# One TensorE order for another inside the attention chunks of a cross-attention and mixture-of-experts kernel

## The edit

The four score products of a chunk are issued in a row, into four banks: `bank_s` for the first pair and a second two-bank tile, `bank_o`, made of the banks of values (and transposes) and of the output, for the second pair. The second pair therefore waits for the copies out of those two banks, `vbd_ready` and `t_ready`, in place of the first pair's exponentials. TensorE's order in a chunk becomes scores, keys, queries, output of the chunk before, values, and then all four weighings; in chunk 0, where `transpose_h(1)`, the bias product and the queries stand in place of keys and queries, these follow all four scores as well. ScalarE and VectorE do their four exponentials and caps together, near the head of the chunk, and ScalarE takes the values of the last chunk in the chunk before it. The output projection of chunk 6 is a plain fp32 product (8 products) and no longer one in parts (12), so its rounding and its rest go. The bias product uses another bank.

```diff
--- before.py
+++ after.py
@@ -36,7 +36,7 @@
 XB = ((0,), (1,), (2, 3), (4, 5), (6,), (7,))
 XB_OF = {c: n for n, cs in enumerate(XB) for c in cs}
 DELTA_IN = {2: 0, 3: 1, 4: 2, 5: 3, 6: 4, 7: 5}
-OUT_PARTS = range(2, NCH - 1)
+OUT_PARTS = range(2, NCH - 2)
 STATS_IN = {1: (3, 4), 3: (5,)}
 C_BQ, C_BK, C_BV, C_BD, C_BS, C_RS = 0, KT, 2 * KT, 3 * KT, 3 * KT + PM, 3 * KT + PM + 1
 C_N = C_RS + 1
@@ -145,10 +145,11 @@
         dl, e2 = sb("dl", [P, TPG]), sb("e2", [P, TPG])
         s12, r1, r2 = sb("s12", [P, TPG]), sb("r1", [P, TPG]), sb("r2", [P, TPG])
 
-        low = [es.enter_context(nc.psum_tensor(f"bank{n}", [P, 512], f32)) for n in range(3)]
+        low = [es.enter_context(nc.psum_tensor(f"bank{n}", [P, 512], f32)) for n in (1, 2)]
         b_rows = es.enter_context(nc.psum_tensor("bank_s", [P, 1024], f32))
-        high = [es.enter_context(nc.psum_tensor(f"bank{n}", [P, 512], f32)) for n in range(5, 8)]
-        banks = [*low, b_rows[:, 0:512], b_rows[:, 512:1024], *high]
+        high = [es.enter_context(nc.psum_tensor(f"bank{n}", [P, 512], f32)) for n in (5, 6)]
+        b_next = es.enter_context(nc.psum_tensor("bank_o", [P, 1024], f32))
+        banks = [b_next[:, 512:1024], *low, b_rows[:, 0:512], b_rows[:, 512:1024], *high, b_next[:, 0:512]]
         b_t, b_q, b_k, b_s, b_pv, b_den, b_o = (banks[0], banks[1], banks[2], banks[3:5], banks[5],
                                                 banks[6], banks[7])
         b_q0 = (banks[6], banks[5])
@@ -171,7 +172,7 @@
             return b_t if c else b_q
 
         def b_th(c):
-            return b_t if c < 2 else b_q
+            return (b_t, b_den)[c] if c < 2 else b_q
 
         def b_t2(c):
             return b_gt if c % 2 else b_sg
@@ -374,13 +375,16 @@
 
             def scores(c, b0):
 
-                if b0:
-                    pe.wait_ge(e_ready, BPC * c + b0)
+                if b0 and c:
+                    pe.wait_ge(vbd_ready, c + 1)
+                    if c > 1:
+                        pe.wait_ge(t_ready, c - 1)
+                rows_of = (b_rows, b_next)[b0 // 2]
                 for b in (b0, b0 + 1):
                     for hf in range(KT):
                         for r in range(2):
-                            rows, o = slice(64 * r, 64 * r + 64), b % 2 * 256 + hf * P
-                            done = matmul(b_s[r][:, o:o + P],
+                            rows, o = slice(64 * r, 64 * r + 64), 512 * r + b % 2 * 256 + hf * P
+                            done = matmul(rows_of[:, o:o + P],
                                           kt_sb[c % 2][rows, hf, b, :, :].rearrange("p r s -> p (r s)"),
                                           qbd[rows, c % 2, hf, :, b * S:(b + 1) * S])
                 done.then_inc(s_psum, 1)
@@ -393,8 +397,6 @@
                                vbd[:, c % 2, b, hf * PPH + j, :, :], p_sb[:, b, hf, j, :])
 
             def denominators(c):
-                if c == 0:
-                    pe.wait_ge(bias_ready, 1)
                 for hf in range(KT):
                     for j in range(PPH):
                         done = matmul(b_den[32 * j:32 * j + 32, 0:CH], ones_bd[:, hf, :],
@@ -429,6 +431,7 @@
                     pe.wait_ge(q0_ready, 2)
                     pe.wait_ge(k0_ready, 2)
                 scores(c, 0)
+                scores(c, 2)
                 if c == 0:
                     transpose_h(1)
                     pe.wait_ge(attn_w_in, 16 * 2)
@@ -440,10 +443,7 @@
                 else:
                     transpose_h2(0)
                     transpose_h2(1)
-                scores(c, 2)
-                pe.wait_ge(vbd_ready, c + 1)
-                weigh(c, 0)
-                weigh(c, 1)
+                pe.wait_ge(e_ready, BPC * (c + 1))
                 if c:
                     project_out(c - 1)
                 if nxt:
@@ -451,7 +451,12 @@
                         pe.wait_ge(w_hi_ready, 3)
                         pe.wait_ge(w_rest, 1)
                     values(c + 1)
-                else:
+                pe.wait_ge(vbd_ready, c + 1)
+                if c == 0:
+                    pe.wait_ge(bias_ready, 1)
+                weigh(c, 0)
+                weigh(c, 1)
+                if not nxt:
                     shared_and_gates(0)
                 weigh(c, 2)
                 weigh(c, 3)
@@ -464,7 +469,7 @@
             def bias_through_wo():
 
                 for k in range(KT):
-                    done = matmul(b_den[:, 0:H], vec_sb[:, C_BV + k:C_BV + k + 1].broadcast_to([P, P]),
+                    done = matmul(b_pv[:, 0:H], vec_sb[:, C_BV + k:C_BV + k + 1].broadcast_to([P, P]),
                                   wo_sb[:, k, :], k == 0, k == KT - 1)
                 done.then_inc(bias_psum, 1)
 
@@ -704,40 +709,40 @@
                 act.wait_ge(s_psum, BPC // 2 * c + b // 2 + 1)
                 if b > 1:
                     act.wait_ge(p_ready, BPC * c + b - 1)
-                src = b_rows[:, :].rearrange("p (r b h q) -> p b r h q", r=2, b=2, h=KT)
+                src = (b_rows, b_next)[b // 2][:, :].rearrange("p (r b h q) -> p b r h q", r=2, b=2, h=KT)
                 nc.scalar.activation(e_sb[:, b % 2, :].rearrange("p (h r q) -> p r h q", h=KT, r=2),
                                      src[:, b % 2], ACT.Exp, scale=SCORE_SCALE).then_inc(e_ready, 1)
 
             def attend(c):
                 nxt = c < NCH - 1
                 exp(c, 0)
+                exp(c, 1)
+                if c - 1 in OUT_PARTS:
+                    round_ctxn(c - 1)
+                exp(c, 2)
+                exp(c, 3)
                 if c == 0:
                     take_ht(1)
-                exp(c, 1)
-                if not nxt:
-                    take_v(c)
-                if c - 1 in OUT_PARTS:
-                    round_ctxn(c - 1)
+                if c == OUT_PARTS[0]:
+                    nc.scalar.activation(wo_hi, wo_sb[:, :, :], ACT.Copy).then_inc(wo_hi_ready, 1)
                 if nxt:
                     take_k(c + 1)
                 else:
                     take_h2t(0)
                     take_h2t(1)
-                if c == OUT_PARTS[0]:
-                    nc.scalar.activation(wo_hi, wo_sb[:, :, :], ACT.Copy).then_inc(wo_hi_ready, 1)
                 if c < NCH - 2:
                     normalise(c + 2)
-                exp(c, 2)
-                exp(c, 3)
                 if nxt:
                     take_q(c + 1, (c + 1) % 2)
+                if c == NCH - 2:
+                    normalise2(0)
+                    take_v(c + 1)
                 if c - 1 in DELTA_IN:
                     square_y(DELTA_IN[c - 1])
                 if c < NCH - 2:
                     take_v(c + 1)
                     take_ht(c + 2)
                 elif nxt:
-                    normalise2(0)
                     normalise2(1)
                 else:
                     normalise2(2)
@@ -974,9 +979,15 @@
             def attend(c):
                 last = c == NCH - 1
                 cap(c, 0)
+                cap(c, 1)
                 if c == 0:
                     round_projection(wk_hi, wk_sb)
-                cap(c, 1)
+                if c - 1 in OUT_PARTS:
+                    dve.wait_ge(ctxn_hi_ready, c - OUT_PARTS[0])
+                    V.tensor_tensor(ctxn_lo, ctxn[:, :, :], ctxn_hi.bitcast(f32),
+                                    ALU.subtract).then_inc(ctxn_lo_ready, 1)
+                cap(c, 2)
+                cap(c, 3)
                 if c == 0:
                     round_projection(wq_hi, wq_sb)
                     rest_of_projection(1, wk_hi, wk_lo, wk_sb)
@@ -984,10 +995,6 @@
                     bias_of_out()
                     round_projection(wv_hi, wv_sb)
                     round_ctx(2)
-                if c - 1 in OUT_PARTS:
-                    dve.wait_ge(ctxn_hi_ready, c - OUT_PARTS[0])
-                    V.tensor_tensor(ctxn_lo, ctxn[:, :, :], ctxn_hi.bitcast(f32),
-                                    ALU.subtract).then_inc(ctxn_lo_ready, 1)
                 if last:
                     split_h2t(0)
                     split_h2t(1)
@@ -999,15 +1006,12 @@
                     stats_x(n)
                 if 0 < c < 3:
                     round_weights(c)
-                cap(c, 2)
-                cap(c, 3)
                 if 0 < c < NCH - 2:
                     round_ctx(c + 2)
                 if last:
                     add_delta(DELTA_IN[c])
                 if c:
                     take_delta(c - 1)
-                if c:
                     delta_stats(c - 1)
                 divide(c)
                 if last:
@@ -1015,7 +1019,7 @@
 
             def bias_of_out():
                 dve.wait_ge(bias_psum, 1)
-                V.tensor_tensor(wobv_sb[:, :], b_den[:, 0:H], bo_sb, ALU.add).then_inc(bias_ready, 1)
+                V.tensor_tensor(wobv_sb[:, :], b_pv[:, 0:H], bo_sb, ALU.add).then_inc(bias_ready, 1)
 
             def split_h2t(c):
```

## What the kernel has to compute

```python
# B=32, S=64, H=256, NH=16 heads of HD=16, 8 experts of 64, top 2
def xattn(hs, ctx, mask):            # hs = layernorm(x)
    q, k, v = hs @ Wq.T + bq, ctx @ Wk.T + bk, ctx @ Wv.T + bv     # then split by heads
    scores = einsum('bhsd,bhtd->bhst', q, k) / 4
    scores = clip(where(mask, scores, -10000.0), -50.0, 50.0)
    probs = softmax(scores)
    delta = einsum('bhst,bhtd->bhsd', probs, v) @ Wo.T + bo
    delta = clip(residual_scale, 0, 0.3) * delta
    return layernorm(delta) * ln_gamma + ln_beta
def ffn(h):                          # h = layernorm(x)
    rw, sel = top_k(softmax(h @ gate_w.T), 2);  combine = normalised rw, by expert
    h1 = gelu(einsum('td,ebd->teb', h, wd) + bd) * combine
    return einsum('teb,edb->td', h1, wu) + combine @ bu + gelu(h @ ws_d.T + bs_d) @ ws_u.T + bs_u
x = x + xattn(layernorm(x), ctx_2048, mask)
out = x + ffn(layernorm(x))
```

## Where the time went without the edit

| what | value |
|---|---|
| device time, median of 3 runs | 167.17 us (167.1 to 168.12) |
| the profiled execution: its own time, its span | 167.27 us, 165.4 us |
| TensorE busy | 159.3 us, 96% |
| VectorE busy | 134.4 us, 81% |
| ScalarE busy | 126.3 us, 76% |
| GpSimd busy | 76.5 us, 46% |
| chain that ended last, TensorE's share | 94% |
| exponentials on ScalarE (L708), 32 of them | 599 ns each |
| granted TensorE clock, mean | 1.00 |

### Profiler output for the unedited kernel

How to read it: one execution, slowest core, us unless ns; L and a number is a source line. 1 busy time by engine, 2 the same in 40 slices (tenths; PEclk the granted TensorE clock), 3 DMA queues, 4 the chain that set the end, 5 groups by cost and what they waited for, 6 DMA issues and landing times.

```text
span 165.4 us, 4468 instructions
## 1 busy us (share of the span) xinstructions
PE 159.3 (96%) x1714; PEld 134.4 (81%) x1714; DVE 134.4 (81%) x387; ACT 126.3 (76%) x263; POOL 76.5 (46%) x124
## 2 busy tenths in 40 slices
PE   7999999999999999999999699999999999999992
PEld 5887879888799799897997568769887987797791
DVE  0858849989899999999996799899976963795663
ACT  3187988869889889899999999679487958735710
POOL 2453295784581783884806544616260740024000
PEclk9999999999999999999999999999999999999999
DMA  5999530020020020000000000000030011003003
GB/s 168 379 311 364 203 131 0 2 67 0 8 61 4 0 67 0 4 0 6 0 6 0 4 0 0 0 4 0 2 127 4 0 64 63 0 4 116 12 0 127
DMA packets 7220, 9.55 MB, mean 58 GB/s; under 512 B 672, under 2 KB 5152, under 8 KB 7200
## 3 DMA queue, kind: packets, MB, share of 16 engines
q1 hardware_dynamic: 6704, 8.69, 15.8%
q10 hardware_dynamic: 496, 0.59, 1.1%
HBM read 7.18 MB, written 2.10 MB: 56 GB/s over the span
## 4 chain that ended last, share of the span: by engine, by line
PE 94%; DVE 2%; ACT 1%; issue 1%
PE bank L294 48%; PE bank_s L294 24%; PE bank L557 13%; PE bank L306 3%; PE bank L481 2%; PE bank L544 1%; PE bank L547 1%; PE bank L500 1%; DVE gc_hi L989 1%; PE bank_s L557 1%; PE bank L507 1%; ACT vbd L698 1%; DVE y_sb L1080 0%; DVE y_sb L1085 0%; ACT gc_hi L751 0%
## 5 line engine op out<-in xcount | busy, mean ns | idle before, releaser
L708 ACT ACTIVATE e_sb<-bank_s 128x512 f32<-128x512 f32 x32 | 17.5, 599 | 3.5 <-PE bank_s L294 3.5
L905 DVE TENSOR_SCALAR p_sb<-e_sb,e_cap 128x512 f32<-128x512 f32 x32 | 18.4, 610 | 0.8 <-ACT e_sb L708 0.7
L799 ACT ACTIVATE g_sb<-bank_s,const_sb 128x512 f32<-128x512 f32 x16 | 10.9, 685 | 6.2 <-PE bank_s L294 6.1
L557 PE MATMUL bank<-wup_hi,gc_hi 128*128 128x256 f32 x60 | 15.0, 288 | 0.0
L668 ACT ACTIVATE qbd<-bank,bq_place,const_sb 128x256 f32<-128x256 f32 x30 | 14.7, 590 | 0.2 <-PE bank L294 0.2
L557 PE MATMUL bank<-wup_lo,gc_hi 128*128 128x256 f32 x60 | 14.7, 281 | 0.0
L1207 POOL TENSOR_TENSOR ctx_lo<-ctx_sb,ctx_hi 128x512 fp32r<-128x512 f32 x6 | 7.7, 1280 | 12.3 <-DVE ctx_hi L892 9.1
L698 ACT ACTIVATE vbd<-bank 64x256 f32<-64x256 f32 x32 | 12.2, 380 | 1.6 <-PE bank L294 1.3
L294 PE MATMUL bank_s<-h2t_hi,wdn_hi 128*128 128x512 f32 x32 | 13.4, 417 | 0.0
L1091 DVE TENSOR_TENSOR g_sb<-g_sb,bank 128x512 f32<-128x512 f32 x10 | 6.4, 684 | 7.9 <-PE bank_s L294 4.5
L294 PE MATMUL bank_s<-h2t_hi,wdn_lo 128*128 128x512 f32 x32 | 12.6, 394 | 0.0
(11 more groups left out here) (185 smaller groups left out, 515.0 us busy)
## 6 DMA issues: line engine op xcount, KB each, us to landing
ctx_sb<-in_ctx_t SPq DMA_DIRECT2D x8, 256.0 KB, 2.7
out_y<-y_sb SPq DMA_DIRECT2D x7, 256.0 KB, 2.2
x_sb<-in_x SPq DMA_DIRECT2D x1, 1024.0 KB, 6.0
x_sb<-in_x SPq DMA_DIRECT2D x1, 512.0 KB, 6.3
wdn_sb<-in_wdn SPq DMA_DIRECT2D x1, 512.0 KB, 6.3
wup_sb<-in_wup SPq DMA_DIRECT2D x1, 512.0 KB, 7.1
bgb_sb<-in_rows_bgb SPq DMA_DIRECT2D x1, 384.0 KB, 5.3
x_sb<-in_x ACTq DMA_DIRECT2D x1, 256.0 KB, 3.6
```

Of the source, the lines that this page charges most:

```text
L557: return nc.tensor.matmul(o, w, m, start=False, stop=last, skip_group_check=True)
L708: nc.scalar.activation(e_sb[:, b % 2, :].rearrange("p (h r q) -> p r h q", h=KT, r=2), src[:, b % 2], ACT.Exp, scale=SCORE_SCALE).then_inc ...
L799: nc.scalar.activation(g_sb[:, m, :], b_d[m % 2][:, :], ACT.Gelu, bias=vec_sb[:, C_BD + m:C_BD + m + 1]).then_inc(g_ready, 1)
L905: V.tensor_scalar(p_sb[:, b, :, :, :].rearrange("p h j s -> p (h j s)"), e_sb[:, b % 2, :], e_cap[:, bass.ds(c * BPC + b, 1)], E_LO, ALU.m ...
```

## Expected

TensorE was taken to bound the kernel. Terms of -0.7 us (chunks 3 to 6), +0.7 (chunk 0) and 0 (last chunk) summed to 0: likeliest 167.2 us, 8 in 10 within 165.8 to 169.0.

## On the chip

Run time went up by 1.6%.

The kernel became slower: 170.69 us median of 4 executions (169.23 to 172.78) against 167.13 us. The ratio is 1.016, with a 95% interval of 1.012 to 1.020; it compares fast executions alone and leaves out the one of 172.78 us, which the median counts. Timed once more later, the same kernel took 171.9 us (median of 6) against 167.22: 1.026, 1.022 to 1.031. By these ratios it is 2.7 and 4.4 us slower, by the medians 3.6 and 4.7, and why the two timings differ is part of the explanation.

A forecast was written before the change was run, and what follows sets the result against it.

The forecast's parts named there:

- the last chunk's term: Last chunk: the 1.29 us wait goes, plain products add 0.3 us, output starts 1 us sooner: 0, give or take 0.5.
- The start of the output: Last chunk: the output of chunk 6 was to start 1 us sooner, though TensorE now waits for all four exponentials.
- The plain output: Last chunk: eight plain products take 1.97 us where twelve rounded ones take 1.67, +0.3 us; the 1.29 us wait goes.
- The term of chunks 3 to 6: TensorE, chunks 3 to 6: two switches between plain fp32 and hi/lo products where there were four, -0.7 us in all.
- strongest way to slower: Middle chunks: second scores wait for the value copy; ScalarE's loop could set 11.2 us per chunk, ending at 169.5 us.
- the cost of a switch: TensorE: about 0.09 us for each switch between plain fp32 and hi/lo products; chunks 1 and 2 keep four.
- Chunk 0, +0.7 us: Chunk 0: queries wait 0.6 to 0.7 us for ScalarE's copy of the transposed rows, now behind all four exponentials.

## Afterwards

### Why the prediction was wrong

The forecast was no change, 167.2 us, from three terms: -0.7 us in chunks 3 to 6 (fewer switches on TensorE), +0.7 us in chunk 0 (the queries behind a later copy), and 0, give or take 0.5, in the last chunk. Measured: 170.69 us, ratio 1.016 (1.012 to 1.020), and 1.026 (1.022 to 1.031) when timed again.

**The main cause is the last chunk.** TensorE issues the scores and the transposes, and then waits 2.41 us for the fourth exponential, since the output of chunk 6 overwrites the bank in which the last scores lie; behind that wait its granted clock is 0.55 in the 3.49 us of the output, that is mostly at 1.2 GHz and no longer at 2.4. With the last chunk's order put back alone, and all else of the change kept, the kernel took 166.67 us, a ratio of 0.996 (0.994 to 0.998) to the kernel before: the loss is gone. So it is shown that the order of the last chunk is the loss. That was measured beside the first timing; of the larger loss in the second, some 1.1 us lies in chunk 5 (+1.77 us there against +0.68) and not in the last chunk.

**The step that failed was the last chunk's term, "the output starts 1 us sooner and more work follows it: 0, give or take 0.5".** It measured +2.48 us in the first trace and +4.56 in the second. The first trace, start by start, gives: output 0.23 us sooner; the output itself 1.92 us longer, 1.60 of it the clock; two weighings that now stand behind it 0.71, 0.13 of it the clock; the rest of the chunk 0.08. So the clock is some 1.7 us of the 2.48, and without it the term would still have been about +0.75, since the output started too late. The parts:

- The clock, which the sum did not have at all. Filling the wait with five products that compute nothing left the output's start where it was (6.42 us behind the chunk's first scores, against 6.40) and took the kernel from 171.9 to 169.47 us: the fall of the clock costs 2.4 us there. (Even so that kernel stays 2.25 us behind the one before.) In the first trace it was about 1.7 us (the output in 3.49 us, where at clock 1.00 it took 1.82). With two weighings moved ahead of the wait, six executions of ten had a mean clock of 0.998 or more and took 167.2 to 168.0 us, four had 0.987 to 0.989 and took 168.7 to 169.1, 1.55 us more. The Trainium skill, "TensorE: Matmul & The Clock Gate", Part 1, gives the two levels, 1.2 GHz after idleness and 2.4 GHz when busy; the granted clocks of 0.50 and 1.00 here agree.
- The start of the output. It came 5.49 us behind the chunk's first scores where it was 5.72 before, 0.2 us sooner and not 1. I had the exponentials close up behind one another. In the trace the fourth waited 0.80 us, since the two buffers were full and VectorE's second cap took 1.40 us beside an addition of 1.47 us on GpSimd, where undisturbed it takes 0.49. Without those 0.80 us the output would have started 1.0 us sooner, as forecast (an estimate: 5.49 - 0.80 against 5.72). In the second trace it started 6.40 us behind, 0.7 later than before.
- The plain output, put at +0.3 us for its products. Alone, in the kernel before, it gave 166.83 us, 0.997 (0.995 to 0.999): a small gain, since its rounding and its 1.29 us wait went; in its trace the last chunk took 9.39 us up to the logits and not 10.14. That was not the fault.

**The term of chunks 3 to 6, -0.7 us, failed too**: they measured +0.35 us together in the first trace and +1.20 in the second (chunk 5 alone +0.68 and +1.77). In these four TensorE should have had no waits. In the first trace it had 0.38 us for the rest of the divided context in chunk 3, and in chunk 5 the same wait, 0.41 us (1.44 in the second trace), and 0.32 for the copied values. In chunks 4 and 6, which gained 0.20 us each, the trace lists no wait, but the output starts 0.35 and 0.36 us behind the last query product (0.66 and 0.69 in chunks 3 and 5) where the usual step is 0.11. The prediction had named that loop (ScalarE and VectorE hardly faster than TensorE) as its strongest way to slower, at 169.5 us, and gave it too little weight; but its waits came in two chunks, with short delays in the other two, and by VectorE's subtraction more than by the value copy. In chunk 5 that subtraction was no slower than before (1.79 us against 1.77); TensorE now comes to the output earlier and meets it. With the last chunk's order back, these losses were still there (chunk 5 at 11.57 us), covered by what chunks 1 and 2 and the plain output gained. That kernel's 166.67 us is beside 166.83 for the kernel before with the plain output alone: in chunks 0 to 6 the new order wins and loses about the same.

**Chunks 1 and 2 gained 0.53 and 0.56 us, where the forecast had nothing.** I had taken the cost of a switch for one between hi/lo and plain products, at 0.09 us. The rows show the array's tile shape. Chunk 1 of the kernel before, its two sets of scores (64x128) apart, and what follows each:

```profile
23.28 1.16 PE L294 MATMUL bank_s<-qbd,g_sb 64*128 64x128 f32 x16
24.37 0.38 PE L294 MATMUL bank<-ctx_hi,wk_hi 128*128 128x256 f32 x1
...
27.38 1.16 PE L294 MATMUL bank_s<-qbd,g_sb 64*128 64x128 f32 x16
28.47 0.65 PE L294 MATMUL bank<-p_sb,vbd 128*32 128x64 f32 x32
```

And of the kernel after, the two sets in a row, and the plain output behind the last rounded query product:

```profile
23.28 1.16 PE L295 MATMUL bank_s<-qbd,g_sb 64*128 64x128 f32 x16
24.27 1.06 PE L295 MATMUL bank_o<-qbd,g_sb 64*128 64x128 f32 x16
25.27 0.38 PE L295 MATMUL bank<-ctx_hi,wk_hi 128*128 128x256 f32 x1
...
28.07 0.28 PE L295 MATMUL bank<-ht_hi,wq_lo 128*128 128x256 f32 x1
28.18 1.89 PE L295 MATMUL bank_o<-wo_sb,ctxn 128*128 128x256 f32 x8
```

From hi/lo to plain in one shape (both 128x128) the step is the usual 0.11 us. From scores to weighings, both plain but 64x128 and 128x32, a set apart takes 1.09 us, as much as ahead of the rounded keys; the two sets in a row take 1.99 us together and not 2.18. With all scores in a row and all weighings in a row a chunk has four changes of shape where it had seven, so 0.53 us is some 0.18 us for each (an estimate; the other changes between the two orders are counted in it). The Trainium skill, "TensorEngine Tiling (Array Packing)", Key Properties, has it that changing the tiling mode drains the engine; some 0.18 us a change is what this trace shows for it. At this price chunks 3 to 6 would have gained some 2.2 us (an estimate). They lost 0.35; the late starts of their outputs are 1.6 us of the difference, the late second scores of chunk 5 some 0.5, and the rest is not accounted for.

**Chunk 0, +0.7 us, was right in its mechanism and too large in its sum.** The queries waited 0.76 us for the copy, put at 0.6 to 0.7 (the forecast's own times, the copy at 16.8 to 17.4 us and TensorE there at 16.8, give 0 to 0.6, so how near the wait came is in part luck); but the chunk grew by 0.31 us alone, since here too the scores and the weighings in a row gave some of it back.

### What to carry to other kernels

A wait of TensorE costs its length and then what its clock loses behind it: price both when a change gathers scattered waits into one, and put independent work into the gap even if the work is of no other use (five idle products made this kernel 2.4 us faster, though not as fast as the order that has no such wait). Count switches by tile shape and not by number format. And a change that gains in the steady chunks has to be priced by itself in the last one, where there is no next chunk whose products fill the wait.

### What the runs showed of the hardware

- A single wait of 2.41 us was followed by a granted clock of 0.55 for 3.5 us; one of 2.58 us, with 0.35 us ahead of it, by 0.50 for 3.7 us and 0.74 for the 4.4 us behind. Waits of 0.43, 0.88 and 0.26 us, parted by weighings of 0.4 us, came with a clock of 1.00 in the traced execution; of ten, six had a mean clock of 0.998 or more and four 0.987 to 0.989. In the kernel before, idle times that sum to 1.72 us in the same chunk, the longest 1.29 us, came with a clock of 1.00.
- Some VectorE operations that meet one on GpSimd take well over twice their time: a cap of 0.49 us took 1.40 beside an addition of 1.47, and a subtraction of 0.67 took 1.79 beside one of 1.41. Not all do: in the last chunk two subtractions with one operand in PSUM took 1.29 us together, their usual time, beside an addition of 1.27. Where GpSimd's addition started 0.31 us after the pair of caps and not 0.60, TensorE's wait in chunk 5 was 1.44 us and not 0.41. The Trainium skill, "Trainium Architecture — The Big Picture", What this means for kernel authors, calls the port that these two share an exclusive lock; the durations of the operations that were held up agree.
